# Gate logits taken from extra columns of the value and output projections, with two moves in the schedule

### Which function is being tuned?

```python
# attention, for each head
scores = (q @ k.T + lam * (q_cos @ k_cos.T + q_sin @ k_sin.T)) * scale   # causal
out = softmax(scores) @ v                 # q, k, v = x @ Wq, x @ Wk, x @ Wv
x1 = layernorm(x + out @ Wo)
# mixture of experts
gating = softmax(x1 @ Wg + bg)            # 8 logits for each token
top2 = argsort(gating)[..., -2:]
h = silu((x1 @ W1[e] + b1[e]) * (x1 @ W3[e] + b3[e]))
y = sum over the two e: gating[e] * (h @ W2[e] + b2[e])
result = layernorm(x1 + y @ Wf + bf)
```

### What was edited?

The layer norm is linear up to the row's mean and standard deviation, so the logits before the bias are rstd * (x + out @ Wo) @ C, where C is Wg with the mean of each column taken away. The change computes x @ C as eight extra columns of the value projection (kept for all tokens in `from_x`), and out @ (Wo @ C) as eight extra columns of the output projection; the product Wo @ C is made once, ahead of the first routed chunk (`fold_turn`, `fold`). The turning of x1, its copies by ScalarE and the product with Wg go away; normalising no longer stands ahead of the choice of experts, and putting rows waits for it instead. The value projection is now four pieces of 264 columns in place of two of 512, in two halves at two places of the order, and VectorE keeps it with eight copies a chunk in place of two. In the plan a chunk of the first sequence counts as loaded 50,000 ns after its inverse is stored in place of 10,000, and the engine times of the routing steps are set anew. The loads of the second expert weights and two biases all stand behind the load of the last chunk, where two blocks of the weights stood ahead of it. Wo moves into the routing's room in SBUF. The core of the diff:

```diff
-RING_KINDS = ("max", "turn_max", "project", "turn", "gates", "count")
-ROUTE = ([("divide",)] + [("project", t) for t in range(TPC)] + [("root",), ("scale",), ("normalise", 0), ("normalise", 1)]
-         + [("turn", k) for k in range(DK)] + [("gates",), ("exp",), ("choose",), ("count",)])
+RING_KINDS = ("max", "turn_max", "fold_turn", "fold", "project", "count")
+FOLD = [("fold_turn",), ("fold",)]
+ROUTE = ([("divide",)] + [("project", t) for t in range(TPC)]
+         + [("root",), ("scale",), ("exp",), ("normalise", 0), ("choose",), ("normalise", 1), ("count",)])
+FIRST_LOADED = 50000
...
-        weight_v = n.sb(early, "weight_v", [P, DK, D])
+        weight_v = n.sb(early, "weight_v", [P, DK, D + NE])
+        raw_gate = n.sb(early, "raw_gate", [P, DK, NE])
+        mean_of_rows = n.sb(early, "mean_of_rows", [P, P])
...
+            for k in range(DK):
+                mm = pe.matmul(maxima.ring[0][:, 0:NE], mean_of_rows[:, :], raw_gate[:, k], start=(k == 0), stop=(k == DK - 1))
+            mm.then_inc(s_mean, 1)
...
-            def project_v(i, p):
-
-                for half in range(2):
-                    for t in range(2):
-                        tokens = slice((2 * half + t) * P, (2 * half + t + 1) * P)
-                        for k in range(DK):
-                            mm = pe.matmul(ps_a[half][:, t * D:(t + 1) * D], x_t[:, p, k, tokens], weight_v[:, k],
-                                           start=(k == 0), stop=(k == DK - 1))
+            def project_v(i, p, half):
+
+                if half == 0 and isinstance(i, int) and i == 0:
+                    pe.wait_ge(s_gate, 2)
+                for t in range(2 * half, 2 * half + 2):
+                    if half == 1:
+                        pe.wait_ge(s_v, 2 * (TPC * i + t - 1))
+                    for k in range(DK):
+                        mm = pe.matmul(ps_a[t % 2][:, 0:D + NE], x_t[:, p, k, t * P:(t + 1) * P], weight_v[:, k],
+                                       start=(k == 0), stop=(k == DK - 1))
                     mm.then_inc(s_vp, 1)
...
+                (lambda i, p: project_v(i, p, 0), 1),
                 (lambda i, p: project_qk(i, p, K), 1),
                 (lambda i, p: project_phase(i, p, K), 1),
-                (project_v, 1),
+                (lambda i, p: project_v(i, p, 1), 1),
...
+            dve.wait_ge(s_mean, 1)
+            mean = maxima.ring[0][:, 0:NE].rearrange("p (o e) -> p o e", o=1).to_broadcast([P, DK, NE])
+            for to in (centred[:, :], weight_v[:, :, D:D + NE]):
+                dve.tensor_tensor(to, raw_gate[:, :], mean, ALU.subtract).then_inc(s_gate, 1)
...
-            def keep_v(i, p):
-                for half in range(2):
-                    dve.wait_ge(s_vp, 2 * i + half + 1)
-                    if since(i, 1):
+            def keep_v(i, p, half):
+                for t in range(2 * half, 2 * half + 2):
+                    dve.wait_ge(s_vp, TPC * i + t + 1)
+                    if t == 0 and since(i, 1):
                         dve.wait_ge(s_vout, 16 * i)
-                    dve.tensor_copy(v_sb[:, 2 * half:2 * half + 2, :, 0:HD].rearrange("p t h d -> p (t h) d"),
-                                    ps_a[half][:, :].rearrange("p (t d) -> p t d", d=HD)).then_inc(s_v, 1)
+                    dve.tensor_copy(v_sb[:, t, :, 0:HD], ps_a[t % 2][:, 0:D].rearrange("p (h d) -> p h d", d=HD)).then_inc(s_v, 1)
+                    dve.tensor_copy(from_x[:, TPC * i + t], ps_a[t % 2][:, D:D + NE]).then_inc(s_v, 1)
...
-            self.arrived[g // NQ * QC + c] = self.free["pe"] + LOADED
+            self.arrived[g // NQ * QC + c] = self.free["pe"] + (LOADED if n >= NQ * QC else FIRST_LOADED)
+
+    def route_steps(self):
+        return FOLD + ROUTE if self.routed == 0 else ROUTE
...
+        if kind == "exp":
+            self.hold = last
+        if kind == "normalise":
+            last = self.hold if part[0] == 0 else self.chosen
+        if kind == "choose":
+            self.chosen = last
+            last = 0
+        self.due = 0 if kind == "project" and part[0] < TPC - 1 else last
...
+            routing.load(sp, NCH - 1, s_store, s_kept)
             sp.wait_ge(s_pv, QUADS * STEPS)
             sp.wait_ge(s_scores, QUADS * len(UNITS))
-            for to, rows in later[:2]:
-                sp.dma_start(to, rows).then_inc(routing.s_last, 16)
-            routing.load(sp, NCH - 1, s_store, s_kept)
-            for to, rows in later[2:]:
+            for to, rows in later:
                 sp.dma_start(to, rows).then_inc(routing.s_last, 16)
             routing.keep_rows(sp, NCH - 1)
...
+    def turn_weight(self, pe, bank, ident):
+
+        for k in range(DK):
+            for m in range(DK):
+                mm = pe.transpose(bank[:, k * D + m * P:k * D + m * P + P], self.wo[:, m, k * P:(k + 1) * P], ident[:, :])
+        mm.then_inc(self.s_turned, 1)
+
+    def keep_turned(self, dve, bank):
+
+        dve.wait_ge(self.s_turned, 1)
+        dve.tensor_copy(self.wo_t[:, :].rearrange("p k d -> p (k d)"), bank[:, :]).then_inc(self.s_kept_t, 1)
+
+    def fold(self, pe, bank):
+
+        pe.wait_ge(self.s_kept_t, 1)
+        for m in range(DK):
+            for k in range(DK):
+                mm = pe.matmul(bank[:, m * NE:(m + 1) * NE], self.wo_t[:, k, m * P:(m + 1) * P], self.centred[:, k],
+                               start=(k == 0), stop=(k == DK - 1))
+        mm.then_inc(self.s_fold, 1)
+
+    def keep_folded(self, dve, bank):
+
+        dve.wait_ge(self.s_fold, 1)
+        dve.tensor_copy(self.wo[:, :, D:D + NE], bank[:, 0:DK * NE].rearrange("p (k e) -> p k e", e=NE)).then_inc(self.s_folded, 1)
...
+        if i == 0:
+            pe.wait_ge(self.s_folded, 1)
         for k in range(DK):
-            mm = pe.matmul(bank[:, 0:D], self.a_raw[:, k, t * P:(t + 1) * P], self.wo[:, k], start=(k == 0), stop=(k == DK - 1))
+            mm = pe.matmul(bank[:, 0:D + NE], self.a_raw[:, k, t * P:(t + 1) * P], self.wo[:, k], start=(k == 0), stop=(k == DK - 1))
         mm.then_inc(self.s_y, 1)
-
-    def turn(self, pe, bank, i, k, ident):
-
-        if k == 0:
-            pe.wait_ge(self.norm.s_done, (i + 1) * TPC)
-        for t in range(TPC):
-            mm = pe.transpose(bank[:, t * P:(t + 1) * P], self.x1[:, i % 2, t, k * P:(k + 1) * P], ident[:, :])
-        mm.then_inc(self.s_np, 1)
-
-    def project_gates(self, pe, bank, i):
-
-        pe.wait_ge(self.s_nt, DK * (i + 1))
-        multiply_rows(pe, bank[:, 0:TPC * NE].rearrange("p (t e) -> p t e", e=NE), self.x1_t, self.wg).then_inc(self.s_g, 1)
...
-    def keep_turned(self, act, bank, i, k):
-
-        act.wait_ge(self.s_np, DK * i + k + 1)
-        if k == 0 and i >= 1:
-            act.wait_ge(self.s_g, i)
-        act.copy(self.x1_t[:, k], bank[:, :]).then_inc(self.s_nt, 1)
...
+        dve.tensor_tensor(self.gates[:, t], bank[:, D:D + NE], self.from_x[:, i * TPC + t], ALU.add).then_inc(self.s_res, 1)
+        dve.wait_ge(self.s_res, 2 * (i * TPC + t + 1))
...
+        gates = self.gates[:, :]
+        self.step(dve, dve.tensor_tensor(gates, gates, self.per_row(self.norm.rstd[:, :]), ALU.mult))
+        self.step(dve, dve.tensor_tensor(gates, gates, self.per_expert(self.bias_g[:, :]), ALU.add))
+        self.step(dve, dve.tensor_reduce(self.col[:, :], gates, AX.X, ALU.max))
+        dve.tensor_tensor(gates, gates, self.per_row(self.col[:, :]), ALU.subtract).then_inc(self.s_shift, 1)
...
+            pool.wait_ge(self.norm.s_done, (i + 1) * TPC)
```

More of the change, by code:

```diff
@@ L86 @@
 WO_AT = ATT_SMALL + 8 * KB + 128
-SMALL = WO_AT + 2 * KB
-SMALL_SIZE = 5600
+SMALL = WO_AT + KB
+SMALL_SIZE = 6624
 class Names:
@@ L342, in take_early, with prepare @@
             self.take(dve, self.ring[tile % len(self.ring)], tile, *self.early[tile])
-def prepare(nc, block, small, x, Wq, Wk, Wv, Wqp, Wkp, lambda_raw, q_parts, k_parts, v_rows, first_quad, maxima):
+def prepare(nc, block, small, x, Wq, Wk, Wv, Wqp, Wkp, lambda_raw, Wg, centred, from_x, q_parts, k_parts, v_rows, first_quad, maxima):
     with ExitStack() as stack:
@@ L405, in prepare @@
         s_feat = n.sem("features_ready")
+        s_mean = n.sem("gate_mean")
+        s_gate = n.sem("gate_centred")
         s_vp = n.sem("v_projected")
@@ L409, in prepare @@
         s_vout = n.sem("v_stored")
-        CONSTS = 4
-        WEIGHT_LOADS = 16 * (5 + GROUPS)
+        CONSTS = 5
+        WEIGHT_LOADS = 16 * (6 + GROUPS)
         Q, K = 0, 1
@@ L423, in _ @@
                 sp.dma_start(raw_weights[:, w], src.rearrange("(k p) n -> p k n", p=P)).then_inc(s_w, 16)
-            sp.dma_start(weight_v[:, :], Wv.rearrange("(k p) n -> p k n", p=P)).then_inc(s_w, 16)
+            sp.dma_start(weight_v[:, :, 0:D], Wv.rearrange("(k p) n -> p k n", p=P)).then_inc(s_w, 16)
+            sp.dma_start(raw_gate[:, :], Wg.rearrange("(k p) n -> p k n", p=P)).then_inc(s_w, 16)
             for duo in range(GROUPS):
@@ L436, in store_v @@
             def store_v(i, p):
-                sp.wait_ge(s_v, 2 * i + 2)
```

(98 more changed lines are left out.)

1 line of the change is left out of this document (removed).

### Where does the old version spend its time?

The page is one execution under the profiler, slowest core; times in us unless marked ns, Lnnn a source line. Parts: engine busy times, 40 slices in busy tenths (PEclk is TensorE's granted clock), DMA queues, the critical chain, the costliest instruction groups (busy, mean ns, idle before and its releaser), DMA issues.

```text
span 1950.3 us, 28346 instructions
## 1 busy us (share of the span) xinstructions
PE 1745.6 (90%) x9130; PEld 899.8 (46%) x9131; DVE 1253.9 (64%) x3023; ACT 896.9 (46%) x1052; POOL 345.7 (18%) x476
## 2 busy tenths in 40 slices
PE   6999889999999589999999999998449999999955
PEld 3544344444444244434443444443226666666634
DVE  3688886787787457767776776863135555555536
ACT  2875765555555345455544555565212212222126
POOL 0000021111210103221221231222221111111241
PEclk9999889999999889889998998998769999999978
DMA  3465343020110320230220210332551111111134
GB/s 103 158 233 184 127 154 130 22 84 7 65 47 2 121 62 29 74 96 8 73 97 7 72 55 7 110 123 85 189 200 45 43 49 43 44 48 43 46 121 154
DMA packets 104971, 163.71 MB, mean 84 GB/s; under 512 B 11136, under 2 KB 65184, under 8 KB 104480
## 3 DMA queue, kind: packets, MB, share of 16 engines
q1 hardware_dynamic: 89312, 126.76, 19.8%
q0 software_dynamic: 15552, 35.56, 5.3%
HBM read 92.10 MB, written 69.54 MB: 83 GB/s over the span
## 4 chain that ended last, share of the span: by engine, by line
PE 70%; DVE 5%; DMA 4%; ACT 4%; issue 3%; SPq 3%; POOL 1%; ACTq 0%; DVEq 0%; POOLq 0%
PE att_ps_s L1125 22%; PE exp_ps_h L1810 13%; PE att_ps_o L1144 12%; PE att_ps_m L272 9%; PE exp_ps_y L1828 6%; ACT att_probs L1184 2%; PE att_ps_m L1488 2%; SPq L1005 2%; PE exp_ps_t L1818 2%; DMA att_sums<-att_out_t 1%; DVE att_maxima L282 1%; DMA route_a_inv<-inv_rows 1%; PE att_ps_m L1362 1%; PE exp_ps_x L1799 1%; DMA att_queries<-att_max_row 1%
## 5 line engine op out<-in xcount | busy, mean ns | idle before, releaser
L1184 ACT ACTIVATE att_probs<-att_ps_s 128x1024 f32<-128x1024 f32 (+3 forms) x640 | 562.6, 895 | 507.3 <-PE att_ps_s L1125 496.6
L1125 PE MATMUL att_ps_s<-att_queries,att_keys 49*128 49x512 f32 (+3 forms) x2560 | 634.6, 569 | 34.1 <-ACT att_probs L1184 21.2
L282 DVE TENSOR_REDUCE att_maxima<-att_ps_m 128x1 f32<-128x512 f32 x768 | 487.6, 684 | 136.5 <-PE att_ps_m L272 130.9
L272 PE MATMUL att_ps_m<-att_keys,att_queries 48*128 48x512 f32 (+3 forms) x1280 | 483.6, 587 | 22.3 <-DVE att_maxima L282 10.3
L272 PEld LDWEIGHTS att_ps_m<-att_keys,att_queries 48*128 48x128 f32 x1280 | 188.8, 189 | 315.3 <-DVE att_maxima L282 144.6
L1125 PEld LDWEIGHTS att_ps_s<-att_queries,att_keys 49*128 49x128 f32 x2560 | 241.5, 193 | 158.4 <-ACT att_probs L1184 100.4
L285 DVE CUSTOM_DVE_ANT_0 att_ps_m<-att_ps_m,att_future 128x128 f32<-128x128 f32 (+3 forms) x512 | 241.0, 513 | 75.4 <-PE att_ps_m L272 73.9
L1144 PE MATMUL att_ps_o<-att_probs,att_values 128*32 128x512 f32 (+3 forms) x2560 | 277.7, 548 | 1.2 <-POOL att_probs L1261 1.1
L1810 PE MATMUL exp_ps_h<-keep_w,exp_rows_t 128*128 x568 | 257.3, 596 | 5.7 <-DVE exp_rows_t L1844 5.7
L1886 ACT ACTIVATE exp_hidden<-exp_product 128x512 f32<-128x512 f32 x71 | 44.8, 631 | 340.3 <-DVE exp_product L1869 340.3
L1261 POOL TENSOR_SCALAR_AFFINE_SELECT att_probs<-att_probs 128x512 f32<-128x512 f32 x128 | 84.1, 658 | 429.4 <-ACT att_probs L1184 429.2
(11 more groups left out here) (178 smaller groups left out, 1448.3 us busy)
## 6 DMA issues: line engine op xcount, KB each, us to landing
att_queries<-q_parts SPq DMA_DIRECT2D x64, 192.0 KB
att_keys<-k_parts SPq DMA_DIRECT2D x64, 192.0 KB
exp_rows<-sorted_rows SPq DMA_DIRECT2D x71, 129.0 KB, 2.3
v_rows<-pre_v_sb SPq DMA_DIRECT2D x8, 1024.0 KB, 4.8
q_parts<-pre_waves SPq DMA_DIRECT2D x16, 512.0 KB, 5.4
k_parts<-pre_waves SPq DMA_DIRECT2D x16, 512.0 KB, 6.1
att_values<-v_rows SPq DMA_DIRECT2D x32, 256.0 KB
out_parts<-att_out_t POOLq DMA_DIRECT2D x32, 256.0 KB, 3.1
```

The source lines that it names most:

```text
L272: pe.matmul(bank[:, 0:width], self.queries[g % 2][half, c, r, P * q:P * q + P], self.keys[g % 2][half, k, r, 0:width], start=True, stop=Tr ...
L282: dve.tensor_reduce(to, bank[:, 0:width], AX.X, ALU.max).then_inc(self.s_mr, 1)
L1125: mm = pe.matmul(score_tile(unit, first, last)[:, e], keys[g % 2][half, k // TPC, r, P * (k % TPC):P * (k % TPC) + P].bitcast(F32), querie ...
L1184: act.activation(probs[:, step % PROBS, DUO * r:DUO * r + DUO, first:last], score_tile(unit, first, last), ACT.Exp, scale=SCALE).then_inc( ...
```

### How fast was the old version?

| what | us |
| --- | --- |
| median of three runs | 1943.61 |
| the profiled execution's own time | 1952.01 |
| span of the profiled execution | 1950.3 |
| TensorE (PE) busy with matmuls | 1745.6 (90%) |
| VectorE (DVE) busy | 1253.9 (64%) |
| ScalarE (ACT) busy | 896.9 (46%) |
| last value sum of attend ends at | 1382.8 |
| first expert matmul (turning rows) starts at | 1444.69 |
| from last issue to landing of the last chunk's inverse sums, in the chain that ended last | 8.20 |

### Faster or slower?

Run time went down by 3.6%.

The kernel takes 1876.82 us, the median of four runs (1874.46 to 1882.54), against 1944.19 us before; the ratio is 0.9643, with a 95% interval of 0.9596 to 0.9691. That is 67 us less. The two profiled executions differ by more, 1950.3 against 1872.8 us of span, because the one of before took 1952.01 us, 8 above its median, and the one of after was the fastest of its runs.

The account below looks back on a forecast made before the run. TensorE was taken to set the pace through attention; after it every step of the last chunk's routing chain counts. The terms -23 - 18 - 8 - 3 + 5 = -47 us gave 1897 us, range 1878 to 1922.

Parts of the forecast that it names:

- The first chunk later: In attention, at the first routed chunk: routing it 40 us later fills TensorE's 25.9 us idle gap with work, 23 us gained.
- The removed work: TensorE's turning of x1 and gate product, seven chunks inside attention: 21 us, less about 3 given back, 18 us gained.
- The last chunk's exponential: Behind attention: the exponential of the logits starts about 1 us after the norm's shift instead of 9.2, 8 us gained.
- The weights behind the last load: Last chunk: without two weight blocks ahead of the load, the division's 13.8 us wait shrinks, a guessed 3 us gained.
- The added copies in the first stage: First stage: VectorE, busy 42.8 of 50 us, gets more and smaller copies, 5 us of cost.

### Why was the prediction right on the direction and wrong on the size?

The forecast was 1897 us with a range of 1878 to 1922; the kernel takes 1876.8. The main cause of the gain is TensorE's time in attention, 63 of the 77 us between the two traces. Two parts of the change make it, each run without the other: routing the first finished chunk later makes attention 41.1 us shorter (1092.4 against 1133.5 us, with nothing else changed), and the rest of the change, above all the logits from extra columns, 21.1 us (1112.4 us, with the first chunk at its early place).

**The first chunk later: "I count 23 us", measured 41.** This is the step that failed most, in size: the prediction counted the wait at the first routed chunk alone. For that wait the mechanism was right: TensorE stood still for 25.9 us because the chunk's data had not come. With the plan left alone and only that load issued some 15 us sooner, the wait was 5.0 us and attention 24.1 us shorter. What the prediction left out is that the later start also moves every other routed chunk of the first sequence. The three quads behind the stall, where no wait was longer than 3.5 us, took 416.6 us in place of 437.4: 15.8 us of it is less busy time for the same matmuls, at a granted clock of 0.97 in place of 0.93, that is, with less time at 1.2 and more at 2.4 GHz, and 5.0 us is less idle time. The eighth quad gave 7.1 us back, at 0.90 in place of 0.96. The prediction put the quads behind the stall at nothing and took durations of TensorE as fixed; of the some 30 us by which its terms fall short of the traces, 18 are here, 10 in the first stage and 3 in the removed work, against 2 too many for the weights.

The windows of the kernel before around the stall show how a wait and the clock hang together (the column after POOL is the granted clock):

```profile
640.00:663.00 23.00, 22.14 (x150) 10.57 (x146) 18.54 (x41) 13.55 (x16) 4.66 (x8) 1.00 0.29 107
663.00:688.90 25.90, 0.02 (x3) 0.02 (x1) 1.36 (x2) 0.00 (x0) 0.24 (x1) 0.58 0.37 121
688.90:705.00 16.10, 14.51 (x76) 8.94 (x78) 11.41 (x30) 6.59 (x9) 1.91 (x3) 0.82 0.06 18
```

TensorE is at full clock from 640 to 663 us and then idles 25.9 us, with a granted clock of 0.58 on average (0.93 in the first 5 us, 0.50 behind them); in the next 16 us the clock is 0.82 on average; the sixteen matmuls of the projection take 6.48 us there, where the same sixteen take 3.72 us in the kernel with the later first chunk. The Trainium skill, "TensorE: Matmul & The Clock Gate", section "HAM oscillation — how this bites in real kernels", describes this: a wait for a transfer drops the clock, and the work behind the wait starts slow. The trace agrees, with these numbers. In the later quads the waits were short, but with the chunks moved TensorE's waits for maxima fell there from 6.1 to 2.2 us and those for the transfer of the maxima's row from 5.1 to 0.6. That fits fewer falls of the clock, but whether these waits are their cause is not settled: no run changed the waits or the clock by themselves.

**The removed work: 18 us forecast, 21.1 measured with all but the later first chunk.** Putting eight transposes and sixteen narrow products a chunk back on TensorE, read by nobody and waited for by nobody, made attention 25.6 us longer in the traces (1095.8 against 1070.2 us) and the kernel 20.3 us longer by the medians. So the work by itself is enough to account for the gain, without the copies and handshakes around it.

**The last chunk's exponential: 8 us forecast, 8.3 measured.** From the start of the norm's shift to the start of the exponential it is 1.07 us in place of 9.39.

**The weights behind the last load: 3 us forecast, about 1 measured.** The division does start 5.6 us sooner after attention's end (15.7 in place of 21.3 us). But the weights then move while the zeros are written to the pads of the sorted table (the rows behind each expert's last filled one), and the first expert matmul comes 19.8 us after the first put in place of 14.8. With the two blocks ahead of the load again, the kernel takes 1878.4 us, and the stretch from attention's end to the first expert matmul is 53.1 us in place of 51.7. The reason the prediction gave was also off: the load of the inverse sums takes about as long as before (8.09 against 8.20 us), and the sooner start comes in the main from the small transfer of the sums ahead of it, which takes 2.42 us, and 6.55 with the two blocks in flight. The Trainium skill, "DMA: Bandwidth & Descriptors", section "Issuing engines are not separate DMA queues", says that transfers started by different engines share the same DMA engines and interleave; the 2.42 and 6.55 us agree, as the sums are started by GpSimd and the weights by SyncE.

**The added copies in the first stage: 5 us of cost forecast, 5.2 us of gain measured.** The sign was wrong. The prediction priced the eight copies and not the split of the value projection into two halves at two places. With the halves together at the old place the first stage took 270.0 us, 20.6 above before, and TensorE waited 13.5 us for tiles still to be copied out; with the split it takes 244.2 us, 5.2 below. So the cost was there, four times as large as thought, and the split paid for it.

The terms as the traces have them are 41 + 21 + 8 + 1 + 5, and about one more in the last chunk, 77 us; the medians differ by 67. The rest is the spread of single executions told above.

### What carries over to other kernels?

Where one engine sets the pace and a fixed plan interleaves work, look first for a wait of that engine on data that the plan counts as already there: here a chunk's load that was issued behind all four chunk loads of the next quad cost 25.9 us of waiting; a sooner issue left 5.0 us of it, and a later place in the plan none. When such a wait goes, or the order behind it changes, read the granted clock of the stages behind it as well, since the same matmuls are not equally long (6.48 and 3.72 us for the same sixteen). And before moving a transfer out of the way of one step, see what it will share the DMA engines with at its new place.

### What was not expected of the hardware?

Moving the four routed chunks of the first sequence in the plan, with no work added or removed, changed the granted clock of three quads from 0.93 to 0.97 and their matmuls' busy time from 417.4 to 401.6 us. A transfer of 8 KB took 2.42 us without, and 6.55 us with, two weight blocks of 1 MB in flight.
